# A fused DLRM tower on one core: two product buffers, rings of 8 groups, a shorter fifth load and one bank for the MLP outputs of a chunk

### What is the reference?

```python
e = stack([tbl_f[ids[:, f]] for f in range(39)], axis=1)        # (1024, 39, 32)
conv1 = einsum('bid,bjd,ijk->bkd', e, e, W1.reshape(39, 39, 128))
hidden1, final1 = conv1[:, :64], conv1[:, 64:]
conv2 = einsum('bid,bjd,ijk->bkd', e, hidden1, W2.reshape(39, 64, 128))
z = sum(concatenate([final1, conv2], axis=1), axis=2)           # (1024, 192)
h = concatenate([z, dense_ctx], axis=1)                         # (1024, 208)
h = maximum(h @ W_top1 + b_top1, 0)                             # 512
h = maximum(h @ W_top2 + b_top2, 0)                             # 256
y = h @ W_top3                                                  # (1024, 1)
```

### Which lines change?

The products get two buffers, used by turns, and VectorE waits for the group two before. `pq` and `gq` hold 8 groups instead of 16. The shifts of the planes are new; the fifth plane has two blocks (78 rows), and the product that reads it too. The rows of a plane are ordered by block and then by field. The outputs of the first MLP layer of a chunk go side by side into one bank, as do those of the second, and ScalarE starts on a layer when all its outputs are there; in the last chunk four of the outputs go into other banks that are free by then.

```diff
-    TURN = max(first + (BLOCKS - 1) * step for first, step in SHIFTS)
-    XROWS = F + TURN + 5
-    RING = 16
+    TURN = max(first + (blocks - 1) * step for first, step, blocks in SHIFTS)
+    KROWS = [F * min(SHIFTS[a][2], SHIFTS[b][2]) for a, b in PRODUCTS]
+    XROWS = F + TURN + 3
+    RING = 8
...
-        z = sb("z", [ROWS, NP, COLS])
+        z = sb("z", [ROWS, 2, NP, COLS])
...
+        def step_bank(c, n):
+            step = (0, 1, 2, 2, 2, 2, 3, 3, 4)[n]
+            own = {3: bank_T, 4: bank_H[0], 5: bank_H[1], 7: bank_G[0]}
+            if c == NCH - 1 and n in own:
+                return own[n][:, 0:CW]
+            at = (n - {2: 2, 3: 6}.get(step, n)) * CW
+            return bank_C[(5 * c + step) % 2][:, at:at + CW]
...
-                return bass.AP(xs_d.tensor, (k * XROWS + first) * COLS, [[COLS, F], [step * COLS, BLOCKS], [1, COLS]])
+                return bass.AP(xs_d.tensor, (k * XROWS + first) * COLS, [[step * COLS, blocks], [COLS, F], [1, COLS]])
...
-                    sp.dma_start(op[:, k % NO, n, :], plane(k, first, step)).then_inc(s_op[k % NO][n], 16)
+                    sp.dma_start(op[0:F * blocks, k % NO, n, :], plane(k, first, step, blocks)).then_inc(s_op[k % NO][n], 16)
...
-                    if k > 0:
-                        dve.wait_ge(s_main, NP * (k - 1) + n + 1)
+                    if k > 1:
+                        dve.wait_ge(s_main, NP * (k - 2) + n + 1)
...
-                        nc.vector.tensor_tensor(z[:, n, cols], op[:, k % NO, a, cols], op[:, k % NO, b, cols],
+                        nc.vector.tensor_tensor(z[0:KROWS[n], k % 2, n, cols], op[0:KROWS[n], k % NO, a, cols], op[0:KROWS[n], k % NO, b, cols],
                                                 ALU.mult).then_inc(s_z, 1)
...
             def finished(c, n):
-                act.wait_ge(s_fin, NM * c + n + 1)
-                return bank_C[(NM * c + n) % 2]
+                done = n + 1 if c == NCH - 1 else (1, 2, 6, 6, 6, 6, 8, 8, 9)[n]
+                act.wait_ge(s_fin, NM * c + done)
+                return step_bank(c, n)
...
             def mlp1(c):
+                copied(c, 2)
                 for m in range(MC1):
                     cols = slice(m * P, (m + 1) * P)
-                    if m == 0:
-                        copied(c, 2)
-                    bank = copied(c, 1 + m)
-                    matmul(bank[:, 0:CW], wt1c_sb[:, cols], c2_sb[:, :], True, False)
-                    matmul(bank[:, 0:CW], wt1f_sb[:, cols], f1_sb[:, col:col + CW], False, True).then_inc(s_fin, 1)
+                    matmul(step_bank(c, 2 + m), wt1c_sb[:, cols], c2_sb[:, :], True, False)
+                    matmul(step_bank(c, 2 + m), wt1f_sb[:, cols], f1_sb[:, col:col + CW], False, True).then_inc(s_fin, 1)
...
-SHIFTS = [(0, 0), (3, 6), (4, 3), (17, 2), (0, 8)]
+SHIFTS = [(0, 0, 3), (1, 9, 3), (3, 15, 3), (16, 6, 3), (0, 7, 2)]
```

More of the change, by code:

```diff
@@ L168, in _, with plane @@
             sp.dma_start(base_sb[:, :], base).then_inc(s_ids, 16)
-            def plane(k, first, step):
-                return bass.AP(xs_d.tensor, (k * XROWS + first) * COLS, [[COLS, F], [step * COLS, BLOCKS], [1, COLS]])
+            def plane(k, first, step, blocks):
+                return bass.AP(xs_d.tensor, (k * XROWS + first) * COLS, [[step * COLS, blocks], [COLS, F], [1, COLS]])
             for k in range(NK):
@@ L179, in _ @@
                     sp.wait_ge(s_z, 2 * NP * (k - NO + 1))
-                for n, (first, step) in enumerate(SHIFTS):
+                for n, (first, step, blocks) in enumerate(SHIFTS):
                     if n == 3 and 0 < k < NK - 1:
                         write_rows(sp, k + 1)
-                    sp.dma_start(op[:, k % NO, n, :], plane(k, first, step)).then_inc(s_op[k % NO][n], 16)
+                    sp.dma_start(op[0:F * blocks, k % NO, n, :], plane(k, first, step, blocks)).then_inc(s_op[k % NO][n], 16)
                 if k == 0:
@@ L399, in main @@
                     for h in range(2):
-                        last = matmul(bank_H[k % 2][64 * h:64 * h + HID, :], w1s[:, n, :], z[:, n, h * HALF:(h + 1) * HALF],
+                        last = matmul(bank_H[k % 2][64 * h:64 * h + HID, :], w1s[0:KROWS[n], n, :], z[0:KROWS[n], k % 2, n, h * HALF:(h + 1) * HALF],
                                       first=n == 0, last=n == NP - 1)
@@ L406, in copied @@
                     pe.wait_ge(s_fc, NM * c + n)
-                return bank_C[(NM * c + n + 1) % 2]
             def conv2(c):
@@ L412, in conv2 @@
                     pe.wait_ge(s_w2, 16)
-                bank = copied(c, -1)
+                copied(c, -1)
                 pe.wait_ge(s_pgc, NF * CHUNK * (c + 1))
                 for f in range(ILO):
-                    last = matmul(bank[0:K2, 0:CW], w2f[:, f, :], pq[:, f, at:at + CW], f == 0, f == ILO - 1)
+                    last = matmul(step_bank(c, 0)[0:K2, :], w2f[:, f, :], pq[:, f, at:at + CW], f == 0, f == ILO - 1)
                 last.then_inc(s_fin, 1)
@@ L424, in final1 @@
                     pe.wait_ge(s_gqc, NF)
-                bank = copied(c, 0)
+                copied(c, 0)
                 for f in range(THIRD):
                     for h in range(2):
-                        last = matmul(bank[64 * h:64 * h + FIN1, 0:CW // 2], w1f[:, f, :],
+                        last = matmul(step_bank(c, 1)[64 * h:64 * h + FIN1, 0:CW // 2], w1f[:, f, :],
                                       gq[:, f, at + h * CW // 2:at + (h + 1) * CW // 2], f == 0, f == THIRD - 1)
@@ L435, in mlp1 @@
                     pe.wait_ge(s_mlp, 16 * 7)
+                copied(c, 2)
                 for m in range(MC1):
                     cols = slice(m * P, (m + 1) * P)
-                    if m == 0:
-                        copied(c, 2)
-                    bank = copied(c, 1 + m)
-                    matmul(bank[:, 0:CW], wt1c_sb[:, cols], c2_sb[:, :], True, False)
-                    matmul(bank[:, 0:CW], wt1f_sb[:, cols], f1_sb[:, col:col + CW], False, True).then_inc(s_fin, 1)
+                    matmul(step_bank(c, 2 + m), wt1c_sb[:, cols], c2_sb[:, :], True, False)
+                    matmul(step_bank(c, 2 + m), wt1f_sb[:, cols], f1_sb[:, col:col + CW], False, True).then_inc(s_fin, 1)
             def mlp2(c):
                 for m in range(MC2):
-                    bank = copied(c, 1 + MC1 + m)
                     for kc in range(MC1):
@@ L449, in mlp2 @@
                             copied(c, 3 + kc)
-                        last = matmul(bank[:, 0:CW], wt2_sb[:, kc, m * P:(m + 1) * P], r1[:, kc, :], kc == 0, kc == MC1 - 1)
+                        last = matmul(step_bank(c, 2 + MC1 + m), wt2_sb[:, kc, m * P:(m + 1) * P], r1[:, kc, :], kc == 0, kc == MC1 - 1)
                     last.then_inc(s_fin, 1)
             def mlp3(c):
-                bank = copied(c, 1 + MC1 + MC2)
                 for kc in range(MC2):
                     copied(c, 3 + MC1 + kc)
-                    last = matmul(bank[0:1, 0:CW], wt3_sb[:, kc:kc + 1], r2[:, kc, :], kc == 0, kc == MC2 - 1)
+                    last = matmul(step_bank(c, NM - 1)[0:1, :], wt3_sb[:, kc:kc + 1], r2[:, kc, :], kc == 0, kc == MC2 - 1)
                 last.then_inc(s_fin, 1)
@@ L514, in pair_rows @@
     for a, b in PRODUCTS:
[L515 to L519, removed]
+        for block in range(BLOCKS):
+            for f in range(fields):
+                used = block < min(SHIFTS[a][2], SHIFTS[b][2])
+                p, q = ((f + first + step * block) % fields for first, step, _ in (SHIFTS[a], SHIFTS[b]))
+                new = used and (p, q) not in seen
+                if used:
+                    seen.update([(p, q), (q, p)])
                 direct.append(p * fields + q if new else -1)
```

### What did one profiled run look like?

The page is one execution under the profiler, slowest core; times in us unless marked ns, Lnnn a source line. Parts: engine busy times, 40 slices in busy tenths (PEclk is TensorE's granted clock), DMA queues, the critical chain, the costliest instruction groups (busy, mean ns, idle before and its releaser), DMA issues.

```text
span 473.2 us, 7913 instructions
## 1 busy us (share of the span) xinstructions
PE 410.1 (87%) x2688; PEld 229.4 (48%) x2688; DVE 295.1 (62%) x465; ACT 285.7 (60%) x934; POOL 312.3 (66%) x324
## 2 busy tenths in 40 slices
PE   0007598779998999999999999999999999999987
PEld 0002233235554565556555465556555655556576
DVE  3416578658567776765666667777776566668430
ACT  0012077576576747776777647774777677764752
POOL 4777777777777777777777777777777777700000
PEclk9999599898999999999999999999999999999999
DMA  8585687778887888878788888888887888887000
GB/s 226 131 210 160 185 268 242 202 219 253 211 247 230 273 208 217 270 221 232 210 245 230 231 224 253 236 249 220 240 241 209 224 246 240 235 248 239 3 1 0
DMA packets 43934, 99.69 MB, mean 211 GB/s; under 512 B 9803, under 2 KB 21973, under 8 KB 43766
## 3 DMA queue, kind: packets, MB, share of 16 engines
q1 hardware_dynamic: 29090, 85.25, 59.9%
q0 software_dynamic: 10240, 5.26, 8.2%
q10 hardware_dynamic: 4564, 8.68, 6.9%
HBM read 90.76 MB, written 8.39 MB: 210 GB/s over the span
## 4 chain that ended last, share of the span: by engine, by line
POOL 62%; issue 20%; PE 9%; DMA 5%; ACT 2%; DVE 1%; SPq 1%; DVEq 0%
POOL gath L161 62%; PE bank_C L362 4%; PE bank_H L362 3%; DMA op<-xs_d 2%; DMA gath<-in_table,ids_sb 2%; PE bank_G L362 1%; DMA xs_d<-gath 1%; DMA base_sb<-in_base 1%; DVE z L210 1%; ACT pq L249 1%; ACT gq L249 1%; PE bank_T L369 0%; ACT xblk L249 0%; SPq L183 0%; DVE gq L229 0%
## 5 line engine op out<-in xcount | busy, mean ns | idle before, releaser
L161 POOL DMA_INDIRECT gath<-in_table,ids_sb x320 | 312.1, 975 | 102.2 <-issue 97.2
L210 DVE TENSOR_TENSOR z<-op 117x512 f32<-117x512 f32 x448 | 280.7, 697 | 143.7 <-DMA op<-xs_d 136.8
L362 PE MATMUL bank_H<-z,w1s 117*64 117x512 f32 x896 | 223.9, 624 | 52.0 <-DVE z L210 51.2
L362 PEld LDWEIGHTS bank_H<-z,w1s 117*64 117x64 f32 x896 | 56.5, 139 | 146.1 <-issue 97.3
L362 PEld LDWEIGHTS bank_G<-xblk,hx 128*103 128x103 f32 x512 | 67.3, 169 | 50.9 <-issue 26.8
L362 PE MATMUL bank_G<-xblk,hx 128*103 128x156 f32 x512 | 83.6, 307 | 0.4 <-DVE gq L229 0.4
L249 ACT ACTIVATE gq<-bank_G 39x156 f32<-39x156 f32 (+5 forms) x279 | 77.8, 279 | 3.2
L249 ACT ACTIVATE hx<-bank_T 128x512 f32<-128x512 f32 x31 | 18.7, 602 | 94.5 <-PE bank_T L369 94.5
L249 ACT ACTIVATE xblk<-bank_X 32x156 f32<-32x156 f32 x256 | 74.3, 290 | 2.2
L249 ACT ACTIVATE pq<-bank_G 64x240 f32<-64x240 f32 (+1 forms) x192 | 64.5, 336 | 4.3 <-PE bank_G L362 0.8
L362 PE MATMUL bank_C<-pq,w2f 128*128 128x128 f32 x320 | 37.7, 278 | 0.2 <-ACT pq L249 0.2
(11 more groups left out here) (22 smaller groups left out, 112.0 us busy)
## 6 DMA issues: line engine op xcount, KB each, us to landing
op<-xs_d SPq DMA_DIRECT2D x160, 468.0 KB
gath<-in_table,ids_sb POOLq DMA_INDIRECT x320
xh<-xs_d ACTq DMA_DIRECT2D x32, 156.0 KB
xs_d<-gath SPq DMA_DIRECT2D x32, 140.0 KB
xs_d<-gath SPq DMA_DIRECT2D x32, 100.0 KB
w2f<-in_w ACTq DMA_DIRECT2D x1, 1280.0 KB, 10.4
wt_sb<-in_wt ACTq DMA_DIRECT2D x1, 512.0 KB, 12.2
xs_d<-gath SPq DMA_DIRECT2D x32, 15.0 KB
```

Source lines behind the costliest of these rows:

```text
L161: pool.indirect_dma_start(out=gath[:, k % NG, j, :], out_offset=None, in_=table, in_offset=bass.IndirectOffsetOnAxis(ap=ids_sb[:, k, j:j + ...
L210: nc.vector.tensor_tensor(z[:, n, cols], op[:, k % NO, a, cols], op[:, k % NO, b, cols], ALU.mult).then_inc(s_z, 1)
L362: return nc.tensor.matmul(dst, lhsT, rhs, start=first, stop=last)
```

### How long did it take before?

| what | value |
|---|---|
| median of 3 runs | 476.08 us (475.70 to 476.29) |
| profiled execution, its own time | 475.04 us |
| its span in the profile | 473.2 us |
| TensorE matmul busy | 410.1 us (87%) |
| GpSimd busy | 312.3 us (66%) |
| VectorE busy | 295.1 us (62%) |
| ScalarE busy | 285.7 us (60%) |
| DMA | 99.69 MB, 211 GB/s over the span, 224 to 253 GB/s in most slices from 270 us to 430 us |
| granted TensorE clock, mean | 0.982 of full speed |

### Did it help?

The kernel now needs 134.4% more time.

The changed kernel takes 1114.9 us (median of 4 runs, 1113.78 to 1116.9) against 475.89 us before: a ratio of 2.344 (95% interval 2.339 to 2.350). The profiled execution took 1113.78 us, with a span of 1112.0 us.

What follows compares the result with a forecast made beforehand. GpSimd's gathers were taken to set the pace, so only what lies behind them could move the end: 476.1 - 0.5 (fewer load bytes) - 1.1 (MLP banks) = 474.5 us, 8 times in 10 between 470.8 and 476.8.

Steps and rivals of the forecast that it cites:

- the pace of the loads: Operand loads queue behind one another, so bytes count; 116 KB less per group at some 240 GB/s lands 0.5 us earlier.
- spread worse over the DMA engines: Loads reading 39 neighbouring rows three times over might spread worse, giving 478 us; chance of slower by over 0.2%: 0.16.
- the last load's landing of 9.59 us: Operand load on the end's chain, landing near 412 us; in the slower case it grows by a quarter.
- The 0.5 us that the prediction took off for 116 KB less per group: Fifth load drops 156 KB, repeated rows grow from 100 to 140 KB; net 116 KB less, 0.5 us earlier.
- That GpSimd's gathers keep their pace whatever the other engines do: Gathers set the pace, never more than 0.3 us between them, so the last group's rows arrive when they did.
- The second product buffer and the shorter rings: The buffer removes a VectorE wait that is not there, the rings make room for it; neither should move the end.
- The 1.1 us that the shared MLP banks were to give: TensorE's wait for ScalarE to empty a bank, 1.1 us a chunk; the one at 452.23 us in the tail should go.
- The last chunk itself: Last MLP chunk, at the end of the run: its outputs were already apart in time, so no gain was counted.

### Why was the prediction wrong?

**The main cause.** The time went to the way in which the source of a plane's load is written. With the field as its outer dimension (39), a load of 117 rows goes over 13 DMA engines; with the block as its outer dimension (3), over 3, and the two-block load over 2. So say the small packets with which, as I take it, each engine signals its end: 51 fewer per group, which these numbers fit exactly. The loads are 71.6 of 95.9 MB (32 times 2184 KB), so three engines carry three quarters of the bytes: SyncE's queue kept 3.07 of 16 engines busy, against 9.6 before, and a group took 33.2 us. Put alone into the kernel before, this reordering took 1112.2 us in one run, as much as the whole change (1114.9 us). With every block loaded by a DMA of its own, 39 rows each in the same order, the changed kernel took 475.3 us. Slow rows, slow packets or another part of the change are ruled out by these two kernels and by the mean packet, which fell from 156 to 125 ns.

**The step that failed** is the pace of the loads. The sum (476.1 - 0.5 - 1.1 = 474.5 us) let them move at some 240 GB/s as before and counted only their bytes; the changed kernel moved 86 GB/s. The prediction did name the risk (the loads may "spread worse over the DMA engines"), but let only the last load's landing of 9.59 us grow by a quarter, to 478 us in all, within a 16% chance of slower. (A quarter of 9.59 us is 2.4 us, and added to the prediction's own sum it gives 476.9 us, not 478.) It was costed as a few us once, at the end of the run. It is a loss of bandwidth in every group: 13 engines to 3 cannot be a quarter when the 16 engines were 85% busy between 300 and 400 us before. The outer dimension of each access pattern stood in the diff, 39 before and 3 after.

With one DMA per block the rest of the change took 475.3 us. That lies in the predicted range (470.8 to 476.8 us), but cannot be told from no change at all.

**The 0.5 us that the prediction took off for 116 KB less per group** counted the wrong bytes. What counts here is the bytes of the busiest engine. In the fifth load these are 156 KB in either case, 468 KB over 3 engines or 312 KB over 2: the kernel before with only the reordering, and so with the full fifth load, is no slower (1112.2 us, one run). With one DMA per block and the load still shorter, the 0.5 us does not show either: in the profiled run VectorE starts on the third last group at 412.01 us, against 411.99 us before, with its rows written 0.2 us later (395.74 instead of 395.54 us).

**That GpSimd's gathers keep their pace whatever the other engines do**, by which the prediction let the last rows arrive when they did, was read from a run in which a gather buffer was always free. It holds only while the scratch writes land in time. When the loads held those writes up, GpSimd waited 517.3 us for buffers.

**The second product buffer and the shorter rings bring nothing that shows**, as forecast, though they were never run alone. The change with one DMA per block has a ratio of 0.9995 (0.9960 to 1.0029) to before, and with the rows by field again and a full fifth load 1.0001 (0.9965 to 1.0037).

**The 1.1 us that the shared MLP banks were to give**: the prediction took them off for one wait of TensorE for ScalarE in the tail, the last stretch of the run. The mechanism is right, the gain is not shown in the time. With one DMA per block, TensorE's wait for ScalarE (7.9 us in 7 times before) is gone from the list of waits, and the chain runs through the tail without it. The chain of that kernel there (start, us, what), and below it the same stretch of the kernel before:

```profile
449.55 0.71 PE bank_G L374 x4
450.25 1.78 PE bank_C L374 x16
452.04 0.44 PE bank_T L381 x4
...
458.14 6.39 PE bank_C L374 x92
...
468.99 0.38 ACT r L335
```

```profile
451.81 0.38 ACT r L319
...
453.39 0.44 PE bank_T L369 x4
...
459.11 6.39 PE bank_C L362 x92
...
470.45 0.38 ACT r L323
```

The transposes that follow start at 452.04 instead of 453.39 us, 1.35 us earlier, with the last group's products begun at the same 440.6 us in both. Of that, 0.97 us are left when the last chunk begins (458.14 instead of 459.11 us). The last chunk itself, for which the prediction counted nothing, is 0.49 us shorter from there to where ScalarE takes the last output of the second layer (10.85 instead of 11.34 us). The span ends at 471.7 instead of 473.2 us. But the runs of the kernel before spread over 473.3 to 478.1 us, and the interval of the ratio is 0.35% to either side, 1.6 us: a gain of 1.1 to 1.5 us is neither shown nor refuted by the times.

### What carries over to other kernels?

Before timing a reordered DMA, compare the outermost dimension of both its sides before and after: here the DMA went over 13 engines with 39 outermost and over 3 with 3, and that cost more than anything the rest of the change could bring. If the order is needed, issue one DMA per block, so that the long dimension is outermost again (475.3 us here). Price a rival at what its mechanism can do in every round, not as a fraction of one step of the chain.

### What did the runs show that was not expected?

- The count of small packets tells how many engines a DMA used: 51 fewer per group after the change, which fits 13, 3 and 2 engines exactly.
- An issuer whose queue does not drain seems to be held at the issue; the cause is read from the waits, not tested by itself. A load's issue on SyncE had a median of 0.79 us before and 4.13 us after, up to 7.7 us, and everything that SyncE issues behind it is late as well.
- Rows moved faster where few engines were loaded. A 4 KB packet of SyncE's queue took a mean of 166 ns with all loads on 2 or 3 engines, and 217 (before) to 249 ns (one DMA per block) with all on 13. In the kernel with two of the five loads on few engines it took 171 ns while at most three packets of 1 KB or more were under way, and 246 to 251 ns with 10 to 16. What slows them is not shown.
- TensorE, busy for 46% of the span instead of 87%, was granted less clock: 0.738 of full speed on average against 0.982, and its matmul time for the same 2688 instructions rose from 410.1 to 515.6 us. TensorE makes up only 2% of the chain that ended last, so little of the loss can lie there.
